# Local attention: the value product writes its outputs already transposed, the probabilities are normalised instead of the outputs, and ScalarE's table sets are asked for early

### Which function is being tuned?

```python
def local_attention(q, k, v):
    ...
    bk2, bv2 = (look(bk), look(bv))            # the window before and the own one: 64 keys
    ...
    sim = jnp.einsum('bhwie,bhwje->bhwij', bq, bk2) * QK_SCALE
    sim = jnp.where(mask, -jnp.finfo(sim.dtype).max, sim)
    attn = jax.nn.softmax(sim, -1)
    out = jnp.einsum('bhwij,bhwje->bhwie', attn, bv2)
    return out.reshape(b, h, n, d)

def attn_layer(x, Wqkv, qs, ksc, Wo):
    ...                                        # q, k, v; q and k normalised and rotated
    out = local_attention(q, k, v)
    out = out.transpose(0, 2, 1, 3).reshape(b, n, INNER)
    return out @ Wo

def ffn_layer(x, g, bln, W1, b1, W2, b2):
    mu = x.mean(-1, keepdims=True)
    var = ((x - mu) ** 2).mean(-1, keepdims=True)
    xn = (x - mu) / jnp.sqrt(var + 1e-05) * g + bln
    hg = xn @ W1 + b1
    a, gate = jnp.split(hg, 2, -1)
    return a * jax.nn.gelu(gate, approximate=False) @ W2 + b2
```

### What does the change do?

The product of probabilities and values takes the values as the stationary operand (64x64) and the transposed probabilities as the moving one (64x32), where it was the reverse, and writes the outputs with the head's elements on the partitions. The eight transposes of the outputs and the PSUM round through `projected` are gone. ScalarE copies the product from `mixed` to `oT` in the same step, between the squares of the keys and the second group of exponentials. VectorE multiplies the probabilities by the reciprocal sums at the end of the step of their exponentials, where before it multiplied the outputs one step later. The transposes of the probabilities come ahead of the spread of the layer norm's deviation. The squares of the queries come in the middle of the second group of exponentials. ScalarE asks for its table sets with two instructions of their own. The rows of `Wo` are laid out to match on the host.

```diff
@@ -894,7 +894,7 @@
             def probs_across(u):
                 if u is None:
                     return
-                after(pe, exp_ready, u.n, 2, 2)
+                after(pe, normal_ready, u.n)
                 for p in range(PAIRS):
                     ins = nc.tensor.transpose(mixed[:, p // 4, (p % 4) * UNIT:(p % 4 + 1) * UNIT],
                                               probs[u.odd][:, p, :, :].rearrange("t h j -> t (h j)"), ident[:, :])
@@ -906,23 +906,17 @@
                 after(pe, probsT_ready, u.n)
                 moved(pe, u.n)
                 own_wait(pe, passed)
-                for p in range(PAIRS):
+                for k in range(PAIRS // 2):
                     for w in range(4):
                         v = (veven, vodd)[w % 2][u.odd]
-                        for hp in range(2):
-                            part = slice(hp * DH, (hp + 1) * DH)
-                            ins = nc.tensor.matmul(mixed[WIN * w:WIN * w + WIN, hp, p * DH:(p + 1) * DH],
-                                                   probsT[part, p, WIN * w:WIN * w + WIN], v[part, w // 2, p * DH:(p + 1) * DH],
-                                                   start=True, stop=True, tile_position=(hp * DH, WIN * w))
+                        for b in range(2):
+                            p = 2 * k + b
+                            for hp in range(2):
+                                part, to = slice(hp * DH, (hp + 1) * DH), hp ^ b
+                                at = k * UNIT + WIN * w
+                                ins = nc.tensor.matmul(mixed[DH * to:DH * to + DH, b, at:at + WIN], v[part, w // 2, p * DH:(p + 1) * DH],
+                                                       probsT[part, p, WIN * w:WIN * w + WIN], start=True, stop=True, tile_position=(hp * DH, to * DH))
                 ins.then_inc(pv_ps, 1)
-
-            def outputs_across(u):
-                if u is None:
-                    return
-                after(pe, o_ready, u.n, 2, 2)
-                for p in range(PAIRS):
-                    ins = nc.tensor.transpose(projected[:, p // 4, (p % 4) * UNIT:(p % 4 + 1) * UNIT], o[:, p, :, :].rearrange("t h e -> t (h e)"), ident[:, :])
-                ins.then_inc(oT_ps, 1)
 
             def out_projection(u):
                 if u is None:
@@ -930,7 +924,7 @@
                 after(pe, oT_ready, u.n)
                 after(pe, wo_ready[u.layer % 2], u.layer // 2, 16, 16)
                 for p in range(PAIRS):
-                    ins = nc.tensor.matmul(line_bank[:, 0:UNIT], wo[u.layer % 2][:, p, :], oT[:, p, :], start=p == 0, stop=p == PAIRS - 1)
+                    ins = nc.tensor.matmul(line_bank[:, 0:UNIT], wo[u.layer % 2][:, p, :], oT[:, p % 2, p // 2, :], start=p == 0, stop=p == PAIRS - 1)
                 ins.then_inc(wo_ps, 1)
 
             def ln_mean(u):
@@ -978,7 +972,7 @@
                     vacated(pe, ((norm_read, at(3), 1, 1),))
                     norms(at(2))
                 if at(7) is not None:
-                    vacated(pe, ((v_ready, at(3), 1, 1), (o_ready, at(5), 2, 2), (hidden_ready, at(8), NFB, NFB)))
+                    vacated(pe, ((v_ready, at(3), 1, 1), (oT_ready, at(5), 1, 1), (hidden_ready, at(8), NFB, NFB)))
                     hidden(at(7))
                 ln_mean(at(6))
                 norms_across(at(2))
@@ -987,18 +981,15 @@
                 scores(at(3), 0)
                 ln_var(at(6))
                 scores(at(3), 1)
-                if at(5) is not None:
-                    vacated(pe, ((rot, at(2), 4, 4), (oT_ready, at(6), 1, 1)))
-                    outputs_across(at(5))
+                if at(4) is not None:
+                    vacated(pe, ((hidden_ready, at(7), NFB, NFB), (v_ready, at(3), 1, 1), (oT_ready, at(5), 1, 1)))
+                    probs_across(at(4))
                 ln_spread(at(6))
-                if at(4) is not None:
-                    vacated(pe, ((hidden_ready, at(7), NFB, NFB), (v_ready, at(3), 1, 1), (o_ready, at(5), 2, 2)))
-                    probs_across(at(4))
                 if at(7) is not None:
                     vacated(pe, ((xn_ready, at(6), 1, 1), (xa_done, at(8), 1, UNITS + 1)))
                     ffn_out(at(7))
                 if at(1) is not None:
-                    vacated(pe, ((oT_ready, at(5), 1, 1), (rot, at(2), 4, 4)))
+                    vacated(pe, ((rot, at(2), 4, 4),))
                     project(KEYS, at(1))
                     if at(1).n == 0:
                         later_ln.tensor_var(pe, 1, ln_small)
@@ -1017,7 +1008,7 @@
                         later_ln.tensor_spread(pe, 1, ln_wide)
                         pe.wait_ge(later_ln.normed_ready, START + 2)
                 if at(2) is not None and not early_values:
-                    vacated(pe, ((o_ready, at(4), 2, 2), (hidden_ready, at(7), NFB, NFB), (v_ready, at(3), 1, 1)))
+                    vacated(pe, ((oT_ready, at(4), 1, 1), (hidden_ready, at(7), NFB, NFB), (v_ready, at(3), 1, 1)))
                     values(at(2))
                 if at(2) is not None:
                     vacated(pe, ((exp_ready, at(3), 2, 2),))
@@ -1089,9 +1080,9 @@
             def outputs_out(u):
                 if u is None:
                     return
-                after(act, oT_ps, u.n)
+                after(act, pv_ps, u.n)
                 after(act, wo_ps, u.n - 1)
-                nc.scalar.activation(oT[:, :, :].rearrange("p g t -> p (g t)"), flat(projected), ACT.Copy).then_inc(oT_ready, 1)
+                nc.scalar.activation(oT[:, :, :, :].rearrange("p a k t -> p (a k t)"), flat(mixed), ACT.Copy).then_inc(oT_ready, 1)
 
             def ln_squares(u):
                 if u is None:
@@ -1121,16 +1112,21 @@
                 norms_out(at(2))
                 gelus(at(7))
                 ln_squares(at(6))
-                outputs_out(at(5))
+                if at(7) is not None:
+                    nc.scalar.preload_act_table_set("exp_and_others")
                 probs_out(at(4))
                 h_out(at(6))
                 exponentials(0, (0, PAIRS), at(3))
                 square(KEYS, at(1))
-                exponentials(1, (0, PAIRS), at(3))
+                outputs_out(at(4))
+                exponentials(1, (0, PAIRS // 2), at(3))
                 square(QUERIES, at(1))
+                exponentials(1, (PAIRS // 2, PAIRS), at(3))
                 if at(1) is not None and at(1).n == 0:
                     later_ln.scalar_out(act, 1, [(slice(0, DH), xa[0:DH, later]), (slice(DH, P), xa[DH:P, CH + 1:SEQ + 1])], mods[:, 0:1])
                 values_out(at(2))
+                if at(6) is not None:
+                    nc.scalar.preload_act_table_set("gelu_and_others")
                 if last_unit(at(7), 4):
                     next_ln.scalar_squares(act, 2)
                 if last_unit(at(7), 2):
@@ -1222,15 +1218,12 @@
                 after(dve, exp_ready, u.n, 2, 2)
                 nc.vector.reciprocal(recip[u.odd][:, :], total[u.odd][:, :]).then_inc(recip_ready, 1)
 
-            def outputs(u):
-                if u is None:
-                    return
-                after(dve, pv_ps, u.n)
-                after(dve, oT_ps, u.n - 1)
+            def normalise(u):
+                if u is None:
+                    return
                 dve.wait_ge(recip_ready, count(u.n))
-                for hp in range(2):
-                    nc.vector.tensor_tensor(o[:, :, hp, :], mixed[:, hp, :].rearrange("t (g e) -> t g e", g=PAIRS),
-                                            bcast_last(recip[u.odd][:, PAIRS * hp:PAIRS * hp + PAIRS], DH), ALU.mult).then_inc(o_ready, 1)
+                nc.vector.tensor_tensor(probs[u.odd][:, :, :, :], probs[u.odd][:, :, :, :],
+                                        bcast_last(recip[u.odd][:, :].rearrange("t (h g) -> t g h", h=2), 2 * WIN), ALU.mult).then_inc(normal_ready, 1)
 
             def residual(u):
                 if u is None:
@@ -1301,7 +1294,6 @@
                 centre(at(6))
                 gated(at(7))
                 ln_var(at(6))
-                reciprocals(at(4))
                 maxima(0, at(3))
                 ln_normed(at(6))
                 maxima(1, at(3))
@@ -1312,7 +1304,6 @@
                     later_ln.vector_rstd(dve, 1, ln_small)
                 norms_in(at(2))
                 newton(at(2))
-                outputs(at(4))
                 residual(at(5))
                 rotate_cos(QUERIES, at(1))
                 rotate_sin(QUERIES, at(1))
@@ -1322,6 +1313,8 @@
                     dve.wait_ge(later_ln.out_ready, START + 2)
                     dve.sem_inc(xa_done, UNITS // 2)
                 scale_keys(at(2))
+                reciprocals(at(3))
+                normalise(at(3))
                 result(at(7))
                 if last_unit(at(7), 4):
                     next_ln.vector_centre(dve, 2, x[:, 0:CH], next_wide)
@@ -1709,7 +1702,9 @@
```

(10 more changed lines are left out.)

### Where does the old version spend its time?

The page is one execution under the profiler, slowest core; times in us unless marked ns, Lnnn a source line. Parts: engine busy times, 40 slices in busy tenths (PEclk is TensorE's granted clock), DMA queues, the critical chain, the costliest instruction groups (busy, mean ns, idle before and its releaser), DMA issues. The chain is left out here.

```text
span 1169.1 us, 46143 instructions; the slowest of 8 cores (1156.9 to 1169.1 us)
## 1 busy us (share of the span) xinstructions
PE 994.6 (85%) x19344; PEld 804.7 (69%) x19344; DVE 784.5 (67%) x1876; ACT 795.9 (68%) x2242; POOL 310.6 (27%) x415
## 2 busy tenths in 40 slices
PE   6876799889998889988999988999889998886636
PEld 3654577777877778777878777777778777765412
DVE  2855567667777567776677767777767776763563
ACT  2842657677878668786787867787868786875212
POOL 0003323323232233333232322333333333210023
PEclk8987899999999899999999999999999999999756
DMA  8113543424446343436334453534364434330000
GB/s 255 67 25 78 98 92 75 92 57 89 83 98 157 73 83 79 98 71 178 66 79 89 86 137 97 103 77 93 75 172 82 96 76 93 61 71 2 1 0 10
DMA packets 37647, 99.72 MB, mean 85 GB/s; under 512 B 9888, under 2 KB 11040, under 8 KB 37312
## 3 DMA queue, kind: packets, MB, share of 16 engines
q0 software_dynamic: 15360, 50.34, 23.5%
q1 hardware_dynamic: 22080, 46.42, 14.7%
HBM read 20.97 MB, written 0.26 MB: 18 GB/s over the span
## 5 line engine op out<-in xcount | busy, mean ns | idle before, releaser
L1068 ACT ACTIVATE loc_probs<-loc_scored,loc_ebias,loc_rnorm 128x64 f32<-128x64 f32 x768 | 299.9, 431 | 5.4 <-DVE loc_ebias L1216 4.9
L829 PE MATMUL loc_projected<-loc_hs,loc_wqk 128*128 128x128 f32 x1536 | 201.0, 286 | 50.4 <-ACT loc_sq L1049 46.0
L829 PEld LDWEIGHTS loc_projected<-loc_hs,loc_wqk 128*128 128x128 f32 x1536 | 187.3, 199 | 61.5 <-ACT loc_sq L1049 54.3
L776 POOL DMA_DIRECT2D loc_ks<-loc_msin x96 | 84.3, 1006 | 395.2 <-DVE loc_msin L1178 383.4
L1068 ACT ACTIVATION_READ_ACCUMULATOR loc_probs<-loc_scored,loc_ebias,loc_rnorm 128x1 f32 x768 | 178.5, 232 | 0.0
L1094 ACT ACTIVATE loc_oT<-loc_projected 128x1024 f32<-128x1024 f32 x48 | 49.3, 1027 | 148.7 <-PE loc_projected L924 148.7
L776 POOL DMA_DIRECT2D loc_qr<-loc_msin x96 | 83.3, 1015 | 238.9 <-DVE loc_msin L1178 238.9
L1178 DVE SCALAR_TENSOR_TENSOR loc_msin<-loc_projected,loc_params,loc_tab 128x1024 f32<-128x1024 f32 x96 | 122.4, 1275 | 0.0
L1049 ACT ACTIVATE loc_sq<-loc_projected 128x1024 f32<-128x1024 f32 x96 | 102.4, 1066 | 23.1 <-DVE loc_msin L1178 14.9
L1169 DVE SCALAR_TENSOR_TENSOR loc_ks<-loc_projected,loc_params,loc_tab 128x1024 f32<-128x1024 f32 x48 | 61.6, 1284 | 63.5 <-PE loc_projected L829 63.5
L1169 DVE SCALAR_TENSOR_TENSOR loc_qr<-loc_projected,loc_params,loc_tab 128x1024 f32<-128x1024 f32 x48 | 61.6, 1284 | 61.2 <-ACT loc_sq L1049 61.2
(11 more groups left out here) (266 smaller groups left out, 1951.2 us busy)
## 6 DMA issues: line engine op xcount, KB each, us to landing
loc_ks<-loc_msin POOLq DMA_DIRECT2D x96, 256.0 KB, 4.1
loc_qr<-loc_msin POOLq DMA_DIRECT2D x96, 256.0 KB, 5.4
loc_veven<-loc_vodd SPq DMA_DIRECT2D x192, 64.0 KB, 2.3
loc_veven<-loc_vodd SPq DMA_DIRECT2D x96, 128.0 KB, 4.0
loc_wqk<-wqk_dram SPq DMA_DIRECT2D x12, 512.0 KB, 8.1
loc_wv<-wv_dram SPq DMA_DIRECT2D x6, 512.0 KB, 9.3
loc_wo<-wo_dram SPq DMA_DIRECT2D x6, 512.0 KB, 9.7
loc_tab<-tables_dram SPq DMA_DIRECT2D x1, 2048.0 KB, 10.4
```

Of the source, the lines that this page charges most:

```text
L776: pool.dma_start(there, msin[i][half:P:2, :], accum_op=ALU.add).then_inc(swap_ready[i], 16)
L829: ins = nc.tensor.matmul(projected[:, p // 4, (p % 4) * UNIT:(p % 4 + 1) * UNIT], wqk[u.layer % 2][:, 1 - i, p * P:(p + 1) * P], hs[u.n % ...
L1068: ins = nc.scalar.activation(probs[u.odd][:, p, hp, :], scored[:, hp, p * 2 * WIN:(p + 1) * 2 * WIN], ACT.Exp, bias=ebias[u.odd][:, k:k + ...
```

### How long did it take before?

| | |
|---|---|
| time, median of 3 | 1187.05 us (1173.16 to 1203.96) |
| the profiled execution | 1170.89 us; span of its slowest core 1169.1 us |
| PE busy | 994.6 us (85%) |
| ScalarE (ACT) busy | 795.9 us (68%) |
| VectorE (DVE) busy | 784.5 us (67%) |
| GpSimd (POOL) busy | 310.6 us (27%) |
| from 300 to 900 us: PE busy, granted clock | 546.3 of 600 us, 0.98 to 0.99 |

### Did it help?

The kernel now needs 2.3% more time.

| | before | after |
|---|---|---|
| time, median of 4 runs each | 1186.04 us (1173.16 to 1203.96) | 1207.63 us (1203.76 to 1209.76) |
| ratio | | 1.0231, 95% interval 1.0159 to 1.0303 |
| span, median of the eight cores | 1164.5 us | 1192.9 us |
| first mask matmul to last one (48 units), median of the cores | 920.4 us | 947.4 us |
| an undisturbed step | 19.05 us | 19.51 us |

The change makes the kernel slower; the interval reaches from 1.6 to 3.0%, so whether by more than 2% is not settled.

The account below looks back on a forecast made before the run. No engine was taken as full: a ring through three engines bounded each step of about 20 us. Laid end to end, 18.7 to 19.5 us saved about 1 us in some 50 steps, 50 us: 1136 us, between 1108 and 1168.

Parts of the forecast that it names:

- about 20 us: Length of each step before the change, forecast as a ring through three engines, none of them full.
- a saving of about 1 us a step: Whole step: 18.7 to 19.5 us in place of 20, in some 50 steps, 50 us.
- laid end to end, 18.7 to 19.5 us: Length forecast for the new step with its links laid end to end, in place of 20 us.
- the durations named beside it (1.03, 1.28, 1.48, 3.8 us): Outputs' copy 1.03, Exp table load 1.28, value product before 1.48, PE's spread, norms and hidden before the next mask 3.8.
- 3.2 us taken out in front of the exponentials: Ring ahead of the exponentials shortened by 0.93 us of transposes, 1.03 us of copy and 1.28 us of table load.
- The 0.93 us of transposes: Outputs' transposes on PE, counted from one PE group's start to the next, claimed to leave the ring before the exponentials.
- 1.8 us should remain: Gain left of 3.2 us at the keys' squares, which wait for rotated keys coming only about 1 us earlier.
- The copy between the two groups of exponentials: ScalarE's copy of the outputs, 1.03 us, returns between the exponentials' groups and may wait for the value product.
- The value product, 1.5 to 2.6 us: PE's product per unit: 1.48 us with eight 32-column tiles, estimated 1.5 to 2.6 with four of 64 and more weights.
- The way in which it might end slower: Value product over 4 us holds back ScalarE's copy and queries' projection; about 1212 us; slower by over 2%: chance 0.06.
- The table load, 1.28 us saved on the path: Exp table load on ScalarE ahead of the exponentials, 1.28 us, claimed to move into a wait.
- VectorE's normalising falls into its waits: VectorE's normalising, about 1.2 us, replaces 1.29 us of work and is claimed to fall into VectorE's waits.

### Why was the prediction wrong?

The main cause of the measured outcome: the change opened both chains that held the step at 19.05 us and closed a third one of 19.51 us, from the scores through TensorE's projection of the keys, the output projection and the value product to ScalarE's copy of the outputs, which now stands ahead of the second group of exponentials, and from the last exponential through TensorE's spread, norms and hidden layer to the next scores. With that copy moved to VectorE the step was 19.00 us; with the value product ahead of the output projection, so that the copy never waited for it, 19.12 us; in the changed kernel it was 19.51 us, 0.46 us over the kernel before, which in 47 steps is 21.6 of the 27.0 us lost between the first step and the last. The other 5.4 us lie in steps at a lowered granted clock, which took 25.1 us a core beyond undisturbed ones where they took 17.6 us before; the cause of that part is not shown. (A step is counted from one matmul of the mask, which opens the scores, to the next.)

Point by point:

- **The length of the step before, "about 20 us".** This is the step that failed, and it decides the side: a saving of about 1 us a step, 50 us in all, and a time of 1136 us were forecast from it. 20 us is 600 us divided by 30 units. It contains steps in which TensorE's granted clock was lowered (0.92 in one of 22.7 us) and others that were held up. An undisturbed step took 19.05 us. The new step was said to be laid end to end, 18.7 to 19.5 us, and was measured at 19.51 us. The links are not listed, but the durations named beside it (1.03, 1.28, 1.48, 3.8 us) are those at a granted clock of 1.00. The upper end was nearly right, but it was set against a mean with disturbed steps in it, which go on in the changed kernel as well. Against 19.05 us the same sum reads "from 0.35 us faster to 0.45 us slower", and no gain of 50 us.
- **3.2 us taken out in front of the exponentials.** In mechanism right: the first exponential comes 2.40 us earlier, with the outputs' transposes and copy gone and the table load in a wait. The sum had 3.2 us. The 0.93 us of transposes were wrongly in it: the probabilities' transposes took their place at the head, and ScalarE's first copy starts 3.54 us after the mask in both kernels. What arrived was one copy (0.98 us from start to start) and the change of table set (1.42 us).
- **"1.8 us should remain" at the keys' squares.** Mis-sized: 0.89 us remained. The prediction had the keys' projection come about 1 us earlier, as 0.93 us of transposes left TensorE ahead of it. It came 0.17 us earlier, because the feed-forward's last group ahead of it waits for the layer norm's normed values, which VectorE began 3.65 us after the mask in both kernels. With the layer norm's spread put back ahead of the transposes the step was 19.18 us: the reordering cost 0.33 us.
- **The copy between the two groups of exponentials.** Seen, and it "may wait for the value product": it waits 0.28 us in every undisturbed step. Summed for what it is, 1.03 us of copy, but not recognised as what closes the chain.
- **The value product, 1.5 to 2.6 us.** Measured 2.07 us where it was 1.48 us. Put ahead of the output projection, where ScalarE no longer waits for it, it made the step 0.39 us shorter: that much of the chain hung on its place.
- **The way in which it might end slower** asked for a product of over 4 us. It was half that. Its figures, a loss near 0.5 us a step and about 1212 us, came close to the 0.46 us and 1207.63 us measured, but by luck, as the mechanism was another. The slower outcome needed no such thing, only the chain as it was laid out and a step before of 19.05 us.
- **The table load, 1.28 us saved on the path.** Where it stood on the path it was not the only chain. The two requests alone, put into the kernel before, left the step at 19.02 us, though the first exponential came 1.4 us earlier, held there by a chain through VectorE: rotation, Newton steps, the outputs read out of PSUM, and then the values' projection into the same banks. Taken out of the changed kernel they left it at 19.52 us. The Trainium skill, "ScalarE: Activation LUTs", section "What ACT_TABLE_LOAD costs", gives about 1,283 ns for the load, which the trace shows to the nanosecond, and 2.66 us for a switch with its drain, which it does not: from the start of the layer norm's h to the first exponential it took 1.71 us with the load between them and 0.29 us without, so a switch cost 1.42 us here.
- **VectorE's normalising falls into its waits.** Right for the changed kernel, and only just: with the queries' squares put back behind all exponentials it came onto the path and the step was 20.00 us.

What stays open: the requests for table sets alone, put into the kernel before, gave a median time of 1166.92 us (3 runs) beside 1184.84 us for the kernel before on the same chip (a single run), while the undisturbed steps differ by 0.03 us. A drain shorter by 4.3 us, read against a profile from another chip, is a quarter of it. With the copy on VectorE the step was no longer than in the kernel before, but the time was 1190.52 us (3 runs) beside the same 1184.84 us, and with the value product first it was 1184.49 us beside 1170.33 us (a run each): the changed kernel's steps at a lowered clock cost it more, and no run shows why. Nor was it tried to combine the layer norm's spread put first with the copy on VectorE.

### What carries over to other kernels?

In a software pipeline over several engines, measure the period between repeats of one instruction and take the commonest value, not span over count; then set the forecast against that. Look at the whole time as well: here a mended step did not yet give a kernel faster than before. Before crediting an instruction that leaves a chain, look for the second chain to the same point: here two of 19.05 and 19.02 us met at one matmul group, so a link taken from the first alone brought 0.03 us. And when the emptying of a PSUM bank moves to another engine, all that stands behind it there now waits for the bank's producer too: ask what that is, and when it ends.

### What I had not expected of the hardware

- 64x64 stationary tiles with 32 moving columns took 2.07 us for 128 matmul records, 64x32 tiles with 64 moving columns 1.48 us, for the same number of multiplications. The mean record of a matmul was no shorter with half the columns (221 against 225 ns).
- A change of table set cost ScalarE 1.42 us from instruction to instruction, hardly more than the load's 1.28 us.
- Undisturbed steps repeat within 0.05 us, on a core and between cores, while the whole time of the kernel before lay between 1173.16 and 1187.05 us in three runs: the steps at lowered clock and the held-up ones took 17 to 36 us from the cores of the kernel before, and 27 to 58 us with the requests left out of the changed one.
